# Attention values in three groups a head, and denominators laid as 128x8 for the reciprocals

**Profile.** How to read it: one execution, slowest core, us unless ns; L and a number is a source line. 1 busy time by engine, 2 the same in 40 slices (tenths; PEclk the granted TensorE clock), 3 DMA queues, 4 the chain that set the end, 5 groups by cost and what they waited for, 6 DMA issues and landing times.

```text
span 544.0 us, 6309 instructions; the slowest of 8 cores (541.7 to 544.0 us)
## 1 busy us (share of the span) xinstructions
PE 526.9 (97%) x2213; PEld 318.6 (59%) x2213; DVE 359.1 (66%) x550; ACT 285.9 (53%) x503; POOL 257.1 (47%) x144
## 2 busy tenths in 40 slices
PE   7999999999999999999999999999999999999997
PEld 5477656556554655445787775654565556454466
DVE  4767718675777477848772873585578557864873
ACT  2654558346745674462165645854484549445410
POOL 3710482955297538380061009185909690947000
PEclk9999999999999999999999999999999999999999
DMA  8120010100010100031010001010001000000004
GB/s 218 55 78 0 2 39 17 43 1 20 19 41 2 57 21 0 4 95 39 2 39 1 0 2 39 2 58 2 20 2 57 0 21 2 18 1 21 0 1 154
DMA packets 9215, 16.23 MB, mean 30 GB/s; under 512 B 2272, under 2 KB 5472, under 8 KB 9184
## 3 DMA queue, kind: packets, MB, share of 16 engines
q1 hardware_dynamic: 8784, 15.50, 9.3%
q10 hardware_dynamic: 400, 0.33, 0.2%
HBM read 10.51 MB, written 2.10 MB: 23 GB/s over the span
## 4 chain that ended last, share of the span: by engine, by line
PE 76%; DVE 11%; ACT 4%; POOL 3%; issue 3%; DMA 1%; SPq 1%; ACTq 0%; DVEq 0%; POOLq 0%
PE bank L989 24%; PE bank L1174 20%; PE bank L1159 10%; PE bank L1058 10%; PE bank L1164 8%; DVE mx L763 6%; POOL sum_pool L567 3%; PE bank L1020 2%; DVE dens L897 2%; DVE k_lh L755 1%; ACT q_hh L625 1%; DMA x_res<-x 1%; PE bank L1074 1%; SPq L465 1%; ACT probs L699 1%
## 5 line engine op out<-in xcount | busy, mean ns | idle before, releaser
L699 ACT ACTIVATE probs<-bank 128x512 f32<-128x512 f32 x256 | 144.4, 597 | 128.1 <-PE bank L1164 127.6
L763 DVE TENSOR_REDUCE mx<-bank 128x1 f32<-128x512 f32 x256 | 162.0, 682 | 60.3 <-PE bank L1058 56.0
L567 POOL TENSOR_TENSOR sum_pool<-sum_pool,probs 128x1024 f32<-128x1024 f32 x68 | 161.8, 2379 | 12.1 <-ACT probs L699 8.4
L1174 PE MATMUL bank<-probs,v_sb 128*64 128x512 f32 x512 | 124.4, 605 | 0.0
L567 POOL TENSOR_TENSOR sum_pool<-sum_dve,probs 128x1024 f32<-128x1024 f32 x14 | 33.2, 2372 | 182.2 <-ACT probs L699 144.1
L1159 PE MATMUL bank<-q_hh,k_lh 128*128 128x512 f32 x256 | 107.1, 419 | 0.0
L1164 PE MATMUL bank<-q_lm,k_h 65*128 65x512 f32 x256 | 101.5, 396 | 0.0
L1058 PE MATMUL bank<-k_lh,q_hh 128*128 128x512 f32 x256 | 89.2, 422 | 4.2 <-DVE mx L763 2.2
L1058 PEld LDWEIGHTS bank<-k_lh,q_hh 128*128 128x128 f32 x256 | 46.2, 189 | 46.9 <-DVE mx L763 26.8
L1159 PEld LDWEIGHTS bank<-q_hh,k_lh 128*128 128x128 f32 x256 | 48.3, 188 | 41.6 <-issue 20.4
L1174 PEld LDWEIGHTS bank<-probs,v_sb 128*64 128x64 f32 x512 | 30.9, 136 | 58.9 <-issue 40.3
(11 more groups left out here) (79 smaller groups left out, 550.9 us busy)
## 6 DMA issues: line engine op xcount, KB each, us to landing
w_stage<-weights SPq DMA_DIRECT2D x15, 512.0 KB, 3.4
recips<-dens SPq DMA_DIRECT2D x96, 32.0 KB, 1.8
y<-x_res SPq DMA_DIRECT2D x8, 256.0 KB, 2.1
x_res<-x SPq DMA_DIRECT2D x3, 512.0 KB, 11.1
sum_pool<-weights SPq DMA_DIRECT2D x1, 512.0 KB, 12.7
x_res<-x ACTq DMA_DIRECT2D x1, 256.0 KB, 6.3
x_res<-x SPq DMA_DIRECT2D x1, 256.0 KB, 6.1
q_lm<-mtile ACTq DMA_DIRECT2D x16, 4.0 KB
```

What stands on the lines that cost most here:

```text
L567: gp.tensor_tensor(sum_pool[:, :], (sum_dve if first else sum_pool)[:, :], probs_of(layer, h, tile)[:, :], ALU.add).then_inc(adds_pool, 1)
L699: sc.activation(probs_of(layer, h, j)[:, half_of(n)], bank[SCORE_BANKS[g % 3]][:, :], ACT.Exp, scale=SCALE).then_inc(exps_done, 1)
L763: v.reduce_max(mx[:, t, n:n + 1], ps[:, :], axis=AX.X).then_inc(dve_drained, 1)
L1174: done = mm(o_ps[h % 2][rows_of(half), :], v_sb[:, j, h * D:(h + 1) * D], probs_of(layer, h, j)[:, half_of(half)], start=(j == 0), stop=(j ...
```

**Timings so far.**

| | before |
|---|---|
| median of 3 runs | 545.93 us (545.67 to 546.85) |
| the profiled execution | 545.69 us, span 544.0 us on its slowest core |
| TensorE busy | 526.9 us, 97% |
| VectorE busy | 359.1 us, 66% |
| ScalarE busy | 285.9 us, 53% |
| GpSimd busy | 257.1 us, 47% |
| TensorE idle until the joined maxima (L1063 waits for L770) | 4.8 us in 8 waits |
| TensorE idle until a maximum frees a bank (L1058 waits for L763) | 2.2 us in 7 waits |
| granted TensorE clock | 0.9 or more in all slices |

**Computes.**

```python
def layer(x, norm_w, norm_b, qkv_w, qkv_b, proj_w, proj_b):   # x: (8, 512, 32, 32)
    x_norm = group_norm(x, norm_w, norm_b)                      # 32 groups, eps 1e-5
    qkv = einsum("bchw,oc->bohw", x_norm, qkv_w) + qkv_b
    q, k, v = split_heads(qkv)                                  # (b, 8, 64, 1024) each
    attn = softmax(einsum("bhdi,bhdj->bhij", q / 8, k), axis=-1)
    out = einsum("bhij,bhdj->bhdi", attn, v).reshape(b, 512, 32, 32)
    return x + einsum("bchw,oc->bohw", out, proj_w) + proj_b
...
x = layer(x, *L0)
x = layer(x, *L1)     # q, k, v interleaved by head; the kernel reorders its weights
```

**Modification.** The values of a head run at steps 1, 4 and 7 (2, 3 and 3 tiles) instead of 1, 3, 5 and 7 (2 each). The maxima are moved within the steps so that fewer of them stand behind values, and VectorE's first add, its reciprocal and its normalisation move to other steps. The denominators of heads 0 to 6 are laid by a DMA as 128x8, inverted in one instruction, joined by a DMA to one row of 1024 (a spare row in `q_lm[0]`), and broadcast by two DMAs to the 128x512 `recips`. Head 6 goes this way too. At the start of layer 1 two V items stand together and the first maxima take other banks.

```diff
-SPREAD_DMAS = QUARTERS * D // QP
+SPREAD_DMAS = HALVES
+Q8 = T // P
...
 MIX = ["v0 v1 m0 v2 m1 v3 v4 m2 m3 v5 m4 m5 m6 m7 v6 r0 v7",
-       "v2 m0 v3 m1 m2 v4 m3 m4 v5 m5 m6 m7 v6 r0 v7"]
-MIX_BANKS = [(W0, W1), (W0, W1), (W2, S0), (W0, W1), (W2, S0), (S1, S2), (W0, W1), (W2, S0)]
+       "v2 v3 m0 m1 v4 m2 m3 v5 m4 m5 m6 m7 v6 r0 v7"]
+MIX_BANKS = [[(W0, W1), (W0, W1), (W2, S0), (W0, W1), (W2, S0), (S1, S2), (W0, W1), (W2, S0)],
+             [(W0, W1), (W2, S0), (W0, W1), (W2, S0), (W0, W1), (S1, S2), (W0, W1), (W2, S0)]]
...
 DVE_START = ["lk0a lk1a m0 lq1a lq0a m1 lk0b lq0b lk1b m2 m3 lq1b m4 m5 m6 m7",
-             "lk1a lk0a lq1a lq0a m0 lk0b lq0b m1 lk1b m2 m3 lq1b m4 m5 m6 m7"]
+             "lk1a lk0a lq1a lq0a lk0b lq0b m0 lk1b m1 m2 m3 lq1b m4 m5 m6 m7"]
...
-EVEN_STEPS = ["MM,,,", "MM,,MM,", "D,MM,,", ",MM,,MM", ",MM,,", ",MM,,", ",,,R", ",,,"]
-ODD_STEPS = [",,,QQ", ",D,KK,", ",,MM,", ",MM,MM,", "MM,,,MM", ",MM,,MM", ",MM,,", ",R,,"]
+EVEN_STEPS = ["MM,,,", "MM,,MM,", "D,MM,,", ",MM,,", "MM,,MM,", ",MM,,", ",,,R", ",,,"]
+ODD_STEPS = [",,,QQ", ",D,KK,", ",,MM,", ",MM,MM,", "MM,,MM,", ",MM,,MM", ",MM,,", ",R,,"]
...
-SPREAD = HEADS - 2
-PIECES = 2
-VALUES_AT = [[], [2, 1]] * (JT // 2)
+SPREAD = HEADS - 1
+VALUES_AT = [[], [2, 1], [], [], [3, 2, 1], [], [], [3, 2, 1]]
...
-ADD_AT = ((1, 3), (1, 0))
-RECIP_AT = ({(4, 0): [0], (4, 1): [1]}, {(1, 1): [0, 1]})
-NORMALIZE_AT = (6, 4)
+ADD_AT = ((2, 0), (1, 0))
+RECIP_AT = ((4, 2), (2, 0))
+NORMALIZE_AT = (6, 7)
...
-LAST_RECIP_AT = 4
+LAST_RECIP_AT = 6
...
-                    sp.wait_ge(recips_made, PIECES * (layer * SPREAD + h + 1))
-                    for c in range(QUARTERS):
-                        half, part = divmod(c, QUARTERS // HALVES)
-                        for row in range(half * D, (half + 1) * D, QP):
-                            sp.dma_start(recips[row:row + QP, part * QN:(part + 1) * QN],
-                                         dens[c * QP:(c + 1) * QP, :]).then_inc(recips_spread, 16)
+                    nth = layer * SPREAD + h + 1
+                    sp.wait_ge(act_drained, upto("act", layer, ("den", h, 0)))
+                    sp.dma_start(dens8[:, :], dens[0:P:QP, :]).then_inc(dens_split, 16)
+                    sp.wait_ge(recips_made, nth)
+                    sp.dma_start(recip_row, dens8[:, :]).then_inc(recips_joined, 16)
+                    sp.wait_ge(recips_joined, 16 * nth)
+                    for n in range(HALVES):
+                        sp.dma_start(recips[rows_of(n), :], recip_row[0:1, half_of(n)].unsqueeze(1).broadcast_to([1, D, NH])).then_inc(recips_spread, 16)
...
-            def reciprocal(layer, h, piece):
-                if piece == 0:
-
-                    dve.wait_ge(act_drained, upto("act", layer, ("den", h, 0)))
-                cols = slice(piece * P, (piece + 1) * P)
-                v.reciprocal(dens[:, cols], dens[:, cols]).then_inc(recips_made, 1)
+            def reciprocal(layer, h):
+                dve.wait_ge(dens_split, 16 * (layer * SPREAD + h + 1))
+                v.reciprocal(dens8[:, :], dens8[:, :]).then_inc(recips_made, 1)
...
                             if j == LAST_RECIP_AT:
-
-                                den = ("den", h - 1, 0)
-                                dve.wait_ge(filled_dve, upto("filled_dve", layer, den))
-                                v.reciprocal(recips[:, :], bank[den_bank][:, :]).then_inc(dve_drained, 1)
-                                normalize(layer, h - 1)
+                                reciprocal(layer, h - 1)
                         elif h > 0 and j == NORMALIZE_AT[h % 2]:
                             normalize(layer, h - 1)
 
+                normalize(layer, LAST - 1)
                 dve.wait_ge(last_filled, layer + 1)
```

More of the change, by code:

```diff
@@ L96, in mixed @@
         elif kind == "m":
-            items.extend(zip(max_pair(0, n), MIX_BANKS[n]))
+            items.extend(zip(max_pair(0, n), MIX_BANKS[layer][n]))
         else:
@@ L218, in for_act @@
 def for_act(item):
-    return item[0] in ("q", "k", "v", "mrow") or (item[0] == "den" and item[1] < SPREAD)
+    return item[0] in ("q", "k", "v", "mrow", "den")
 def for_dve(item):
-    return item[0] == "max" or (item[0] == "den" and item[1] >= SPREAD)
+    return item[0] == "max"
 def pair_work(kind, order):
@@ L297, in build @@
         q_hh = [sb(f"q_hh{i}", [P, T], F32R) for i in range(3)]
-        q_lm = [sb(f"q_lm{i}", [D + 1, T], F32R) for i in range(3)]
+        q_lm = [sb(f"q_lm{i}", [D + 2 if i == 0 else D + 1, T], F32R) for i in range(3)]
         k_lh = [sb(f"k_lh{i}", [P, T], F32R) for i in range(3)]
@@ L305, in build @@
         dens = sb("dens", [P, QN])
+        dens8 = sb("dens8", [P, Q8])
         recips = sb("recips", [P, NH])
@@ L337, in build @@
         par_loaded = sem("par_loaded")
+        dens_split = sem("dens_split")
+        recips_joined = sem("recips_joined")
         recips_spread = sem("recips_spread")
@@ L386, in build @@
         block = ctx.enter_context(nc.Block())
+        recip_row = q_lm[0][D + 1:D + 2, :].bitcast(F32)
         def half_of(n):
@@ L490, in _ @@
                 ahead(CHUNKS + WV0)
+                spread(layer, 6)
                 ahead(CHUNKS + WV1)
@@ L559, in add @@
                         before = (layer, h - 1) if h > 0 else (layer - 1, LAST - 1)
[L560 to L563, removed]
+                        pool.wait_ge(filled_act, upto("filled_act", before[0], ("den", before[1], 0)))
                 else:
@@ L902, in normalize @@
                     dve.wait_ge(last_recips, layer + 1)
-                elif h >= SPREAD:
-                    dve.wait_ge(dve_drained, upto("dve", layer, ("den", h, 0)))
                 else:
@@ L937, in _ @@
                                 mine.append((item, bank[WORK_BANKS[turn % 3]]))
-                            elif for_dve(item):
-                                den_bank = WORK_BANKS[turn % 3]
                             turn += 1
@@ L945, in _ @@
                                 add(layer, h, 2)
-                            for piece in RECIP_AT[h % 2].get((j, n), []) if h > 0 else []:
-                                reciprocal(layer, h - 1, piece)
+                            if h > 0 and RECIP_AT[h % 2] == (j, n):
+                                reciprocal(layer, h - 1)
                             if item[0] == "max":
@@ L1063, in fill @@
                     mm(out[0:JT, 0:P], mcol[:, :], ident_r[:, :], start=True, stop=True).then_inc(filled_act, 1)
[L1064 to L1069, removed]
                 else:
@@ L1163, in scores @@
                     pe.wait_ge(mrow_landed, 16 * (layer * HEADS + h + 1))
-                mm(out, k_h1[s][:, keys], q_lm[s][:, half], start=False, stop=True).then_inc(scores_made, 1)
+                mm(out, k_h1[s][:, keys], q_lm[s][0:D + 1, half], start=False, stop=True).then_inc(scores_made, 1)
             def values(layer, h, j):
```

**Predicted.** TensorE, busy 97% of the span, was taken to bound the attention heads. Odd heads +6.9, even heads -0.8 and last heads -0.4 gave +5.7 us, taken as +4.6 for unplaced slack: 550.5 us, range 542.5 to 555.0.

**After the run.** New time over old: 1.110, so slower.

| | before | after |
|---|---|---|
| median | 545.8 us (545.24 to 546.85, 4 runs) | 605.38 us (604.1 to 606.49, 4 runs) |
| ratio to before | | 1.110, interval 1.108 to 1.112 |
| TensorE busy, idle (core 4, the slowest) | 526.9, 17.1 us | 547.7, 54.9 us |
| VectorE busy | 359.1 us | 333.2 us |
| granted clock, mean of the span | 1.00 | 0.95 |

What follows compares the result with a forecast made beforehand.

Steps and rivals of the forecast that it cites:

- The new chain of small DMAs has several microseconds of slack: Ahead of each normalisation: the chain was said to have several microseconds to spare; no cost was put on it.
- they give 0.4 us back: In the two last heads: the change was said to give 0.4 us back.
- VectorE's reciprocals are only relief: On VectorE beside the values: most of 24 x 0.93 us goes, but TensorE doesn't wait for it; counted only as relief.
- One group of values fewer removes 0.20 us a head, more waits for maxima cost 1.1 us an odd head: TensorE shape changes: 3.2 us saved over 16 heads; later row and longer last group: about +6.9 us over six odd heads.
- 6.9 - 0.8 - 0.4 = 5.7: Sum in us: odd heads +6.9, even heads -0.8, two last heads -0.4, start of layer 1 about nothing.
- the 3.2 us of fewer groups: Value groups on TensorE: one group fewer, about 0.20 us, in each of 16 heads removes 3.2 us.
- -0.1: Even heads: moved tile and new wait at the row cancel except for 0.1 us; -0.8 us in all.
- the 3.9 put down: Odd head, VectorE: the six maxima after the ten start from an empty VectorE and take 3.9 us.
- the wait for the joined maxima: End of an odd head: TensorE already sits 0.66 us for it; the row was to come about 0.2 us later.

**Why the prediction was wrong: the spread of the reciprocals.**

**The main cause.** The change took the whole loss from the two DMAs that broadcast the row of reciprocals, because each reads its half of the row 64 times (together 256 KB a head) from one SBUF partition. They landed 8.8 us after their issue at the median (6.9 to 10.7). With only their source changed to 64 different partitions of another tile, so that the division is left out, and everything else of the change kept, they landed in 2.3 us and the kernel took 546.9 us instead of 605.4 (545.8 before). They cost in three ways. They held up the 4 KB DMA that carries the row of maxima to the queries, issued on another queue amid them, to 6.8 to 7.1 us, with weights in flight or without: TensorE sat 21.3 us in six waits for it. They made head 6's normalisation late, for which TensorE sat 15.8 us in two waits. And the granted clock fell with these waits, to 0.50 for some 6 us behind a wait of 3.6; TensorE's busy time grew by 20.8 us, and with the source changed it was back at 527.2 (526.9 before). 21.3 + 15.8 + 20.8 = 57.9, of 58.6 us between the two profiled spans (602.6 and 544.0).

Set to a rate, 256 KB in the 11.1 us from the first issue to the waiting normalisation are 24 GB/s. Where nothing but the broadcasts and the row was in flight, a window of 10 us shows 27 GB/s with the 16 DMA engines busy for 81% of it, so the engines were all at work. The Trainium skill, SBUF — State Buffer, section "Door 1: The DMA port swizzle", says that DMA bandwidth depends on how many of the 16 SBUF ports the partitions reach, of 435 GB/s in all. An estimate by that page, one port, is 435 / 16 = 27 GB/s; the measured 24 and 27 agree. The runs here tell one partition from 64 apart; whether it is the port or the partition itself that limits was not tried.

**"The new chain of small DMAs has several microseconds of slack": the step that failed.** The prediction gave no time for any of these DMAs and put the whole chain at nothing. The old spread's DMAs landed in 1.8 us, but each read 32 different partitions; the new ones read one each and landed in 8.8 us. With 2.3 us the slack was there: with the source changed TensorE waited for no normalisation. The slack was also asked only of the normalisation and not of other DMAs: when the broadcasts were sent to rows that nobody reads, with the reciprocals' tile filled by a quick DMA, the kernel still took 591.0 us (one run). Of the last heads it said that they give 0.4 us back; in each of the two TensorE waited 8 us instead.

**"VectorE's reciprocals are only relief": the size of the saving was right, that nobody waits for them only in part.** VectorE's busy time fell from 359.1 to 333.2 us; one reciprocal of 128x8 took 0.19 us instead of two of 0.93. But under the new grouping the old reciprocals did hold TensorE up. With them kept, and placed directly ahead of ten maxima in odd heads, the stretch of an odd head between two rows of maxima took 34.5 us, and with the new reciprocal and the source changed 33.8; TensorE's waits on maxima were 5.4 us and 2.0; the kernels took 552.7 and 546.9 us. The prediction had only 1.1 us for such slack, between its sum of 5.7 and the 4.6 it took, and didn't say where it lies. Whether the old ones at other places would have cost as much was not tried.

**"One group of values fewer removes 0.20 us a head, more waits for maxima cost 1.1 us an odd head": the mechanism is there, the sizes and the sign of the sum for the heads were wrong.** The prediction's sum, 6.9 - 0.8 - 0.4 = 5.7, has no term for the 3.2 us of fewer groups, and its text doesn't say whether they are inside the others. With the slow source removed, the stretch from an even head's row to the next odd head's took 33.8 us instead of 33.2 (+0.6, not +1.1), and from the odd row to the even one 19.7 instead of 20.4 (-0.7, not -0.1). From first to last row a layer took 179.1 instead of 179.7 and 179.8 us. VectorE's maxima do bind an odd head, as forecast. The chain of waits up to the row, first with the source changed, then before (core 4 in both), reads:

```profile
197.02 3.10 DVE mx L769 x5
...
205.72 2.51 DVE mx L769 x5
```

```profile
198.79 0.70 DVE mx L763
...
209.02 1.31 DVE mx L763 x3
```

VectorE took ten maxima in 6.14 us, 0.61 each, not 0.65; the six behind them took 3.68, near the 3.9 put down. TensorE's waits for the joined maxima and for a bank stayed at 4.7 and 2.0 us in all. What made the even heads gain 0.7 is not shown. So the heads gain 0.6 to 0.8 us a layer, far less than the 1.6 us a layer of saved shape changes, and they lose it again at the turn between the layers: 86.3 us instead of 83.8. Of that, one tile of values (0.94 us) has only moved behind the last row, and on this core the granted clock was 0.89 in the 16 us before layer 1's first row, where it had been 1.00; another core kept 1.00 there, and its turn grew by 0.9 us. Whether the new order at the start of layer 1 brings the clock down, and which part of it, was not tried. All in all, the kernel with the source changed took 0.3% more than the one before (interval 0.1 to 0.6%), where the forecast was 0.8%.

**A near miss by accident.** With the grouping and the old denominators the kernel took 552.7 us, close to the 550.5 forecast. But it has none of the new denominators that the forecast was made for, and the wait for the joined maxima, which the forecast rested on, stayed at 4.7 us. Of the 7.5 us between the slowest cores (551.5 and 544.0), 3.0 lie between the rows of maxima of the two layers, where the old reciprocals stand ahead of ten maxima, 2.7 at the turn between the layers, 1.4 ahead of the first row and 0.5 at the end.

**What to carry to other kernels.**

Before replacing several DMAs by fewer with a broadcast source, look at how many SBUF partitions one of them reads: one half row read 64 times took 8.8 us to land where 64 half rows of as many partitions took 2.3. Price a DMA also by what else is in flight: a 4 KB transfer on another queue took about 7 us beside the 256 KB, and with it TensorE waited 21.3 us, more than the 15.8 us for the reciprocals themselves. A wait of 3 to 8 us of the bounding engine, here TensorE, is to be priced with the slow clock behind it: about 3 us more behind a wait of 3.6.

**What the runs showed of the hardware that I had not expected.**

- Broadcasts from one partition delay DMAs of other queues: the 4 KB row of maxima took 6.8 to 7.1 us and, behind four such DMAs of 64 KB, 8.1 to 8.25 us. Chunks of weights (512 KB), on the same queue as the broadcasts, took 9.3 us at the median instead of 3.4.
- A 3.6 us pause of TensorE was followed by a granted clock of 0.50, with matmuls 0.43 us apart, for about 6 us. The Trainium skill, TensorE: Matmul & The Clock Gate, section "What's actually happening", says that activity is what releases the throttle and that an idle engine runs at 1.2 GHz. By that the trace agrees: 0.50 behind the pause, 1.00 ahead of it.
- A reciprocal of 128x8 took 0.19 us and one of 128x128 0.93 us: cheap for the 1024 numbers, but the layout costs two extra DMAs ahead of the broadcasts; the one that joins the row took 1.9 us to land, and the trace has no landing time for the one that lays the numbers out.
